# The key bias as a four-row product on TensorE, the keys' high part copied by ScalarE, dummy products in two pauses, and another step table

## The edit

The bias of the keys becomes a fifth product into the same bank: a [4, 96] tile of biases times a [4, 308] tile with ones where the group matches, made once by ScalarE. ScalarE copies the bank to the high part KS (it rounds to float32r), VectorE only subtracts it from the bank for the low part, and the float32 copy KF is gone. Five dummy products stand between the second context product and the transpose of the maxima of batch 0, and the three behind that transpose become four. STEP and MAX_RUN are other tables.

```diff
-MAX_RUN = [[], [2, 2, 3, 3, 2], [0, 5, 2, 2, 1, 1, 1], [1, 3, 3, 2, 0, 1, 2]]
+MAX_RUN = [[], [0, 3, 4, 5, 0], [0, 3, 3, 3, 0, 2, 1], [1, 3, 3, 2, 1, 0, 2]]
...
 STEP = {
     "ln1_stats": [None, None, 0, 5],
-    "ln1_apply": [None, None, 1, 8],
-    "t1": [None, None, 3, 10],
-    "xnt": [None, None, 2, 9],
+    "ln1_apply": [None, None, 1, 7],
+    "t1": [None, None, 3, 11],
+    "xnt": [None, None, 3, 12],
     "q": [None, None, 4, 13],
-    "qh": [None, None, 4, 12],
-    "ql": [None, None, 8, 13],
-    "k": [None, 0, 1, 13],
-    "kx": [None, 1, 2, 13],
-    "vr": [0, 2, 9, 17],
-    "den": [None, None, None, 13],
+    "qh": [None, None, 3, 13],
+    "ql": [None, None, 5, 13],
+    "k": [None, 1, 2, 13],
+    "kx": [None, 1, 3, 13],
+    "vr": [1, 1, 8, 15],
+    "den": [None, None, None, 14],
     "mx": [None, 2, 10, 20],
-    "split_max": [None, 7, 16, 26],
-    "mt": [None, 8, 18, 28],
-    "inverse": [11, 21, 32, 39],
-    "normalise": [13, 23, 35, 39],
-    "project": [14, 23, 34, 46],
-    "residual": [13, 24, 36, 46],
-    "ln2": [15, 29, 38, 47],
-    "t2": [18, 30, 40, 49],
-    "x2h": [17, 29, 40, 48],
-    "x2l": [16, 34, 40, 48],
-    "logits": [19, 32, 41, 50],
-    "sum": [18, 34, 41, 49],
-    "first_pick": [19, 35, 41, 49],
-    "pick": [20, 37, 44, 49],
-    "rt": [24, 40, 47, 54],
-    "ind": [None, 0, 10],
-    "wo": [0],
-    "bo": [1],
+    "split_max": [None, 5, 16, 28],
+    "mt": [None, 7, 18, 28],
+    "inverse": [11, 20, 31, 39],
+    "normalise": [13, 23, 34, 39],
+    "project": [14, 24, 35, 45],
+    "residual": [14, 25, 37, 45],
+    "ln2": [15, 32, 38, 46],
+    "t2": [17, 30, 41, 49],
+    "x2h": [17, 30, 41, 49],
+    "x2l": [17, 32, 41, 49],
+    "logits": [19, 33, 42, 50],
+    "sum": [18, 35, 42, 50],
+    "first_pick": [19, 36, 42, 50],
+    "pick": [20, 38, 43, 50],
+    "rt": [28, 41, 46, 54],
+    "ind": [None, 5, 9],
+    "wo": [1],
+    "bo": [2],
     "bias": [2],
 }
...
-        BK = sb("BK", [KR, G]); BQX = sb("BQX", [KR, G])
+        BK = sb("BK", [G, KR]); GSEL = sb("GSEL", [G, G, LK]); BQX = sb("BQX", [KR, G])
...
             act.wait_ge(const_ready, CONST_RHL)
+            act.activation(GSEL[:], ID[0:G, 0:G].unsqueeze(2).to_broadcast([G, G, LK]), ACT.Copy).then_inc(gsel_ready, 1)
             first_rstd(0)
...
+            def keys_high(b):
+
+                act.wait_ge(filled, DRAIN[("k", b)] + 1)
+                act.activation(KS[:, b % 2], dring[ring_bank(DRAIN[("k", b)])][0:KR, 0:GK].rearrange("p (g k) -> p g k", g=G), ACT.Copy).then_inc(kh_ready, 1)
+
             def kx(b, heads=range(HG)):
 
-                act.wait_ge(ks_ready, b + 1)
+                act.wait_ge(drained, DRAIN[("k", b)] + 1)
...
             xnt(0)
+            keys_high(0)
             act.wait_ge(d_bq, 48)
...
                 for s in due("ind", now):
                     indicator(s)
+                for b in due("k", now):
+                    keys_high(b)
                 if now == STEP["kx"][1]:
                     kx(1)
...
             def keys_k(b):
                 bank = full(("k", b))
-                v.tensor_tensor(KF[:, b % 2], bank[0:KR, 0:GK].rearrange("p (g k) -> p g k", g=G),
-                                BK[:].unsqueeze(2).to_broadcast([KR, G, LK]), ALU.add).then_inc(drained, 1)
-                v.wait_ge(drained, DRAIN[("k", b)] + 1)
-                if b >= 2:
-                    v.wait_ge(kx_ready, HG * (b - 1))
-                step(v.tensor_copy(KS[:, b % 2], KF[:, b % 2]))
+                v.wait_ge(kh_ready, b + 1)
                 lo = slice(GR, 2 * GR)
-                v.tensor_tensor(KS[lo, b % 2], KF[lo, b % 2], KS[lo, b % 2].bitcast(F32), ALU.subtract).then_inc(ks_ready, 1)
+                v.tensor_tensor(KS[lo, b % 2], bank[lo, 0:GK].rearrange("p (g k) -> p g k", g=G), KS[lo, b % 2].bitcast(F32), ALU.subtract).then_inc(drained, 1)
...
                 for g in range(G):
-                    last = pe.matmul(bank[0:KR, LK * g:LK * g + LK], WKX[:, g].rearrange("p a r -> p (a r)"), CTK[:, b],
-                                     start=True, stop=True)
-                last.then_inc(filled, 1)
+                    pe.matmul(bank[0:KR, LK * g:LK * g + LK], WKX[:, g].rearrange("p a r -> p (a r)"), CTK[:, b],
+                              start=(g == 0), stop=False, skip_group_check=True)
+                if b == 0:
+                    pe.wait_ge(gsel_ready, 1)
+                    pe.wait_ge(d_bk, 48)
+                pe.matmul(bank[0:KR, 0:GK], BK[:], GSEL[:].rearrange("p g k -> p (g k)"), start=False, stop=True, skip_group_check=True).then_inc(filled, 1)
...
             context(1)
+            spin(sring[1], 5)
             max_rows(0)
-            spin(sring[1], 3)
+            spin(sring[1], 4)
```

More of the change, by code:

```diff
@@ L261, in build @@
         QX = sb("QX", [KR + MR, QB, G, S], F32R)
-        KF = sb("KF", [KR, 2, G, LK]); KS = sb("KS", [KR, 2, G, LK], F32R)
+        KS = sb("KS", [KR, 2, G, LK], F32R)
         KX = sb("KX", [KR + MR, QB, G * GS], F32R)
@@ L313, in build @@
         var1_ready = sem("var1_ready"); xn_ready = sem("xn_ready"); ql_ready = sem("ql_ready")
-        ct_ready = sem("ct_ready"); cv_ready = sem("cv_ready"); ks_ready = sem("ks_ready"); ver_ready = sem("ver_ready"); den_ready = sem("den_ready")
+        ct_ready = sem("ct_ready"); cv_ready = sem("cv_ready"); kh_ready = sem("kh_ready"); gsel_ready = sem("gsel_ready"); ver_ready = sem("ver_ready"); den_ready = sem("den_ready")
         mhl_ready = sem("mhl_ready")
@@ L358, in _ @@
             for term in range(TERMS):
-                sp.dma_start(BK[GR * term:GR * term + GR, :], b_k).then_inc(d_bk, 16)
+                sp.dma_start(BK[:, GR * term:GR * term + GR], b_k).then_inc(d_bk, 16)
             sp.wait_ge(d_wk, 16)
@@ L920, in _ @@
             ln1_apply(0)
-            v.wait_ge(d_bk, 48)
             keys_k(0)
@@ L1334 @@
         if name == "L0_xattn_b_K":
-            a = np.ascontiguousarray(a.reshape(G, GR).T)
+            a = np.ascontiguousarray(a.reshape(G, GR))
         views = [a]
```

## The program it belongs to

```python
x = x + jnp.tanh(g_xattn[0]) * xattn(_layernorm(x), ctx_1024, mask_BxS2_bk0, W_Q, b_Q, W_K, b_K, W_V, b_V, W_O, b_O)
x = x + jnp.tanh(g_ffn[0]) * ffn(_layernorm(x), Wr, Wg, Wu, Wd, Sg, Su, Sd, expert_bias)
# x [4, 512, 128] f32, ctx_1024 [4, 77, 128] f32, mask [4, 77]

def xattn(q_input, kv_input, key_padding_mask, ...):
    q = q_input @ W_Q + b_Q
    k = kv_input @ W_K + b_K              # the addition that the change moves
    v = kv_input @ W_V + b_V
    # 16 heads of 8
    sim = jnp.einsum('bhqd,bhkd->bhqk', q, k) / jnp.sqrt(jnp.float32(D_H))
    sim = jnp.where(mask, neg_inf, sim)
    attn = jax.nn.softmax(sim, axis=-1)
    out = jnp.einsum('bhqk,bhkd->bhqd', attn, v)
    return out @ W_O + b_O

def ffn(...):   # 8 experts of 64, the best two of each token weighted by softmax, and a shared expert of 128
```

## The kernel as it stood

| | |
|---|---|
| median of 3 runs | 161.13 us (160.96 to 161.38) |
| the profiled execution's own time | 160.56 us |
| its span in the profile | 158.8 us |
| TensorE matmul busy | 144.5 us, 91% of the span, 912 instructions |
| VectorE busy | 114.4 us, 72%, 318 instructions |
| ScalarE busy | 73.6 us, 46%, 130 instructions |
| GpSimd busy | 48.6 us, 31% |
| mean granted clock of TensorE | 0.989 |
| chain that ended last | TensorE 62%, VectorE 23%, ScalarE 7%, issue 3% |

### Its profile

One profiled execution on the slowest core, in us unless ns is written; L12 is line 12 of the kernel. 1 busy time (PEld: TensorE's weight loads), 2 busy tenths in 40 slices (PEclk: granted clock), 3 DMA queues, 4 the chain that ended last, 5 costly groups with the idle time before them and its releaser, 6 DMA issues.

```text
span 158.8 us, 2703 instructions
## 1 busy us (share of the span) xinstructions
PE 144.5 (91%) x912; PEld 103.2 (65%) x912; DVE 114.4 (72%) x318; ACT 73.6 (46%) x130; POOL 48.6 (31%) x90
## 2 busy tenths in 40 slices
PE   6999997779998998989995989989999999999992
PEld 6866977767554464555631443269889798878892
DVE  1857898889996678888996158158769888865652
ACT  3229944761956555574448465381331141221310
POOL 7088100226732880304750004600046202600000
PEclk9999999789999999999999999999999999999999
DMA  4775003400043002410004500000900010010011
GB/s 114 208 183 135 8 0 87 108 6 0 6 110 88 0 2 70 99 33 2 0 8 143 121 0 0 4 0 9 241 18 6 0 66 0 23 45 4 0 68 66
DMA packets 9661, 8.27 MB, mean 52 GB/s; under 512 B 4411, under 2 KB 6575, under 8 KB 9647
## 3 DMA queue, kind: packets, MB, share of 16 engines
q1 hardware_dynamic: 8864, 7.85, 19.3%
q10 hardware_dynamic: 783, 0.25, 0.6%
HBM read 4.65 MB, written 1.08 MB: 36 GB/s over the span
## 4 chain that ended last, share of the span: by engine, by line
PE 62%; DVE 23%; ACT 7%; issue 3%; DMA 2%; POOL 1%; DVEq 0%; ACTq 0%
PE acc L1143 9%; PE dring L1181 9%; DVE MX L810 8%; PE sring L1181 8%; PE sring L1127 6%; PE dring L1223 6%; PE acc L1223 4%; PE dring L1109 3%; PE post L1153 3%; DVE XN L762 3%; PE dring L1097 2%; ACT QX L689 2%; DMA MASKT<-in_mask_BxS_bk 2%; ACT PROB L649 2%; DVE ST L745 2%
## 5 line engine op out<-in xcount | busy, mean ns | idle before, releaser
L649 ACT ACTIVATE PROB<-sring 128x512 f32<-128x512 f32 (+1 forms) x40 | 23.1, 592 | 15.2 <-PE sring L1127 15.1
L810 DVE TENSOR_REDUCE MX<-dring 128x6 f32<-128x462 f32 (+1 forms) x48 | 25.4, 577 | 4.1 <-PE dring L1109 4.0
L699 ACT ACTIVATE XNT<-sring 128x512 f32<-128x512 f32 x20 | 12.0, 598 | 32.3 <-PE sring L1181 32.3
L1143 PE MATMUL acc<-PROB,VBD 128*32 128x512 f32 x192 | 24.9, 603 | 0.0
L1127 PE MATMUL sring<-QX,KX 128*128 128x512 f32 (+1 forms) x48 | 20.8, 477 | 3.3 <-ACT QX L689 1.7
L1127 PEld LDWEIGHTS sring<-QX,KX 128*128 128x128 f32 (+1 forms) x48 | 8.3, 189 | 21.3 <-issue 10.9
L1109 PE MATMUL dring<-KX,QX 96*128 96x308 f32 (+1 forms) x80 | 17.4, 315 | 1.7 <-ACT KX L640 1.2
L1109 PEld LDWEIGHTS dring<-KX,QX 96*128 96x128 f32 x80 | 12.8, 190 | 4.5 <-DVE MX L810 1.9
L496 POOL TENSOR_TENSOR EX<-EULER,DM 128x4 f32<-128x4 f32 x4 | 4.0, 1011 | 32.7 <-DVE DM L893 32.7
L971 DVE TENSOR_TENSOR PROB<-AR,dring 128x512 f32<-128x512 f32 x16 | 11.0, 687 | 0.5
L448 POOL TENSOR_SCALAR VE<-MV 128x4 f32<-128x4 f32 x6 | 1.7, 287 | 30.9 <-DVE MV L748 30.9
(11 more groups left out here) (176 smaller groups left out, 300.9 us busy)
## 6 DMA issues: line engine op xcount, KB each, us to landing
QX<-rw_dram SPq DMA_DIRECT2D x4, 512.0 KB, 5.8
QX<-QH SPq DMA_DIRECT2D x24, 64.0 KB, 2.0
X<-in_x SPq DMA_DIRECT2D x4, 256.0 KB, 2.9
QX<-QL SPq DMA_DIRECT2D x12, 64.0 KB, 2.0
out<-XN SPq DMA_DIRECT2D x3, 256.0 KB, 2.3
WGU<-in_L_ffn_Wg SPq DMA_DIRECT2D x1, 256.0 KB, 4.4
WGU<-in_L_ffn_Wu SPq DMA_DIRECT2D x1, 256.0 KB, 4.4
WD<-in_L_ffn_Wd SPq DMA_DIRECT2D x1, 256.0 KB, 2.9
```

The lines of the kernel that those rows point to most:

```text
L649: act.activation(PROB[0:rows, n % PR], sring[n % 2][0:rows, :], ACT.Exp, scale=DH ** -0.5).then_inc(exp_ready, 1)
L699: act.activation(SL[:, n % 2], sring[n % 2][:], ACT.Silu).then_inc(silu_ready, 1)
L810: v.tensor_reduce(MX[:, b, t, h0:h1], bank[:, 0:(h1 - h0) * LK].rearrange("p (h k) -> p h k", k=LK), AX.X, ALU.max).then_inc(drained, 1)
L1143: pe.matmul(bank[GR * k:GR * k + GR, :], VBD[0:rows, b % QB, c, half, at:at + GR], PROB[0:rows, (CH * b + i) % PR], start=(part == 0), sto ...
```

## Timing with the edit

The kernel now needs 1.8% less time.

| | before | after |
|---|---|---|
| median | 161.05 us (160.77 to 161.38, 4 runs) | 158.24 us (158.07 to 158.32, 4 runs) |
| ratio to before | | 0.9821, 95% interval 0.9805 to 0.9838 |
| profiled execution, its span | 160.56 us, 158.8 us | 158.17 us, 156.4 us |
| TensorE busy | 144.5 us | 147.2 us |
| VectorE, ScalarE busy | 114.4, 73.6 us | 110.7, 75.9 us |

The kernel is 2.8 us faster. TensorE is busy for 2.7 us more in a span that is 2.4 us shorter, so 5.1 us of its idle time are gone.

The account below looks back on a forecast made before the run. TensorE was taken as the bound, with VectorE's order setting the time before the first scores. Terms 0.5 + 0.2 - 1.7 + 1.0 - 0.8 gave -0.8 us, so 160.3 us, between 159.0 and 161.7 us.

Parts of the forecast that it names:

- Of the moved steps I expect nothing on balance: Whole schedule: the steps moved by the new STEP and MAX_RUN tables were counted as no net change in time.
- 1.7 us for the dummies: Around batch 0's row of maxima: dummy products keep TensorE's clock from halving from 29.7 to 33.1 us, -1.7 us.
- 0.2 us that they cost: Before batch 0's transposed maxima: five dummies at about 0.2 us apiece slightly overrun the first pause, +0.2 us.
- the feared case: Second pause alone still halves the clock, 1.7 us not gained, products and dummies paid: 162.0 us; slower overall had 0.20.
- 0.5 us was taken for each: Keys' bias product on TensorE: about 0.5 us per batch, charged in full for batch 0 ahead of the queries.
- +0.7 us (0.5 + 1.0 - 0.8): Keys' path: +0.5 us batch 0's product, +1.0 us batches 1 to 3 with a third hidden, -0.8 us VectorE savings.
- the 0.8 us that VectorE was to give back: VectorE loses addition and cast, about 0.8 us per batch; perhaps -0.8 us shows in total through the maxima.

## Review

### Why the prediction failed: the step table was counted as nothing

The prediction was 160.3 us in a range of 159.0 to 161.7 us; measured were 158.24 us against 161.05 us before, outside the range. The direction was right.

**The main cause.** The change is faster because its step table takes TensorE's waits out of the loop and, with the dummy products and the new path of the keys, leaves no pause after which the granted clock is halved. With the old table put back and all else as changed, the kernel took 162.72 us, 1.0075 of the time before; with the new one 0.9821. In the changed kernel the table is worth 4.1 us, more than the whole gain, and 3.4 us between runs at full clock. From the kernel before, the parts in this order give -0.9 us for the dummies, +2.1 us for the keys' path and -4.1 us for the table. But the table is no gain by itself: with the dummies and with the keys' work left on VectorE it made the kernel 1.5 us slower (0.9944 to 1.0039). The prediction said "Of the moved steps I expect nothing on balance". That is the step that failed. The trace of before showed how much was at stake, though not how much this table would take: TensorE stood 5.23 us between 46 and 100 us, and over the whole span it waited 2.2 us for the split maxima (0.94 us of it the pause ahead of the loop), 1.2 us for masked keys and 0.7, 0.6, 0.6 and 0.5 us for others. After the change it stood 2.70 us in the same stretch.

**Early and late.** With only the entries below step 10 new, the kernel took 160.48 us (0.9962): 1.8 us less than with the old table, where the pause of 1.77 us before batch 1's maxima and the half clock behind it vanish, and the later entries then bring 2.3 us, where three waits for VectorE of 2.6 us in total shrink to 0.2 us. That these waits are the reason is read from the traces and not shown: no entry was tried by itself, nor the later entries without the early ones.

**The clock.** The prediction saw about 3.4 us at half clock behind two pauses of 0.94 and 0.89 us and took 1.7 us for the dummies, less 0.2 us that they cost. The mechanism holds: with the six dummies alone the clock read 1.00 there in the profiled run and 0.999 or more in four of six; the feared case, that the second pause alone still drops the clock, did not come about in those runs, with 0.67 us of the pause left. The size was off: 0.9 us (160.08 us, 0.9944) in place of 1.5 us, as TensorE then waited 0.49 us for a value product of VectorE, and half of the lead was given back one step later. In the changed kernel the same six are worth more: without them the median was 162.17 us, with some ten microseconds at half clock, though one run of the five took 159.13 us. The Trainium skill, "TensorE: Matmul & The Clock Gate", section "What's actually happening", describes half rate as the default state that activity releases; by that rule, the traces agree, as each fall of the clock here follows a stretch in which TensorE was partly idle.

**The product.** 0.5 us was taken for each, from the spacing of two wider products; the rows show 0.68 us in the queue for batch 0 and the queries' products 0.77 us further behind the keys'; the first maximum came 0.84 us later, once 0.15 us that was there before it is taken off. For the whole path, with VectorE's savings counted, the prediction had +0.7 us (0.5 + 1.0 - 0.8). Under the old table it cost 2.1 us (0.9944 to 1.0075), and 1.8 us between runs at full clock. In that kernel TensorE waited 1.77 us for the masked keys of batch 1, against 1.19 us in the kernel before. How much of the 0.8 us that VectorE was to give back is in the 2.1 us is not shown.

**What the prediction did not see.** Under the new table the same path is not a cost. With the keys' work left on VectorE, new table and dummies took 161.87 us, 3.5 us over the changed kernel. There the cast of batch 2's keys took 0.85 us instead of 0.32 and the subtraction 1.42 instead of 0.47, beside GpSimd's work; TensorE waited 2.19 us and lost its clock. With GpSimd's work delayed both were short again, and the time fell to 159.92 us; between runs at the same mean clock it fell by 1.3 to 1.4 us. ScalarE's copy and a subtraction that reads PSUM avoid the collision. How the rest of the 3.5 us divides is not settled: the half clock stayed in three of four runs of that last kernel, and the fourth, at a clock of 0.998, took 157.96 us.

So the parts don't add up one by one: the dummies bring 0.9 or 3.9 us, the product path costs 2.1 us or saves 3.5 us, and of the kernels run only those with all three kept the clock at 1.00 in every run, the changed kernel (four runs) and the one with just the early half of its table (six runs).

### What to carry to other kernels

When a diff changes a schedule, list the bottleneck engine's waits by releaser over the whole span before calling the schedule neutral: here those that the table could move came to 4.9 us, more than any term of the sum, and the change gained 2.8 us. They show what is at stake; they don't say that a given table gets it. Price parts of a change against the schedule they will run in, since a part that costs time in one order can remove a collision in another. Where short pauses halve TensorE's clock, look at every run's granted clock and not at one profile: the kernel with the old table took 161.7 to 161.8 us at a mean clock of 0.999 and more, and 162.7 to 162.9 us at 0.988 and 0.989.

### What the runs showed of the hardware

- Large GpSimd operations on SBUF tiles hold up some of VectorE's. A 96x308 cast from SBUF to SBUF took 0.85 us beside a GpSimd operation of 128x640 and 0.32 us once GpSimd's work was delayed, a 32x308 subtraction of two SBUF tiles 1.42 us beside GpSimd operations of 128x512 against 0.47 us. The addition with one operand in PSUM took its usual 0.47 us beside the 128x640 operation in the same kernel, and so did the changed kernel's subtraction that reads PSUM. Beside a GpSimd operation of only 128x4, at 35.08 us of the kernel before, cast and subtraction were short too (0.32 and 0.47 us). The Trainium skill, "SBUF — State Buffer", section "Who interferes with whom", states that a VectorE operation with two SBUF inputs contends with a GpSimd instruction that reads SBUF, that a cast can do so in a two-port mode, and that an operation with at most one SBUF input outside those modes does not. By that rule, the traces agree for the operations beside those of 128x640 and 128x512.
- One float32 product of only four rows, 308 columns wide, kept TensorE's queue for 0.68 us, as two instructions in the trace.
- In the kernel before, the granted clock fell from 1.00 to 0.50 right behind two pauses of 0.94 and 0.89 us, in the changed kernel without its dummies already within the first, of 0.94 us (it reads 0.95 from 27 to 28 us and 0.50 from 28 to 29 us). How long it stayed low differs from run to run of the same program: the 28 runs of the kernel before beside these experiments had mean clocks of 0.976 to 0.989 and took 160.32 to 161.47 us.
